# Scatters without the wait for their predecessor, and a loop for the routed tiles on four engines

## What was changed

Padding rows get a destination each out of 32 x 13 rows rather than 13. The scatter of a tile waits for its predecessor only from tile LATE - 7 on (the last seven routed tiles). Steps 16 to 139 become a loop of 31 passes of four steps on SyncE, GpSimd, VectorE and ScalarE; steps 140 to 151 stay written out there, and TensorE keeps the bounds of before in `B_WRITTEN_OUT`. In a loop a step's number is not known when the program is built, so its wait values come from registers, and `reach_alone` adds a semaphore increment. SyncE's stop until all scatters have landed, and the first loads of scattered rows (`yg`) for three tiles, move from step LATE + 2 to step LATE + 4.

```diff
--- before.py
+++ after.py
@@ -130,7 +130,7 @@
         table = nc.dram_tensor("table", [TABLE, ENTRY], U32, kind="Internal").ap()
         xn2_rows = nc.dram_tensor("xn2_rows", [TOKENS, CX], F32, kind="Internal").ap()
         res_rows = nc.dram_tensor("res_rows", [TOKENS, C], F32, kind="Internal").ap()
-        y_rows = nc.dram_tensor("y_rows", [2 * TOKENS + FILL, C], F32, kind="Internal").ap()
+        y_rows = nc.dram_tensor("y_rows", [2 * TOKENS + FILL_ROWS * FILL, C], F32, kind="Internal").ap()
 
 
 
@@ -315,7 +315,8 @@
         b_part, b_both, b_done = map(sem, ("b_part", "b_both", "b_done"))
 
         A_STEPS = dict(first=-1, loop_first=8, loop_end=8, end=BATCH + 5)
-        B_STEPS = (0, LATE + 8, LATE + 8, LATE + 8, ALL_TILES - 4, ALL_TILES + 5)
+        B_STEPS = (0, EARLY + 8, LATE - 4, LATE + 8, ALL_TILES - 4, ALL_TILES + 5)
+        B_WRITTEN_OUT = (0, LATE + 8, LATE + 8, LATE + 8, ALL_TILES - 4, ALL_TILES + 5)
 
         def batches(s, k):
 
@@ -324,9 +325,9 @@
         def a_steps(eng, step):
             run_steps(eng, step, **A_STEPS)
 
-        def b_steps(eng, step):
-
-            first, loop1, end1, loop2, end2, end = B_STEPS
+        def b_steps(eng, step, bounds=B_STEPS):
+
+            first, loop1, end1, loop2, end2, end = bounds
             run_steps(eng, lambda s: step(s, lambda k: s.number() is None or EARLY <= s.number() + k < LATE),
                       first, loop1, end1, loop2)
             run_steps(eng, lambda s: step(s, lambda k: s.number() is not None and s.number() + k < LATE),
@@ -519,11 +520,15 @@
                     else:
                         reach(sp, b_both, s.n(-2 - 4 - LATE + 1))
                     sp.dma_start(resg[:, slot, :], shared_rows(res_rows, s, -2)).then_inc(resg_in[slot], 16)
-                    if s.number() == LATE + 2:
+                if not routed(-2) and (s.number() is None or s.number() >= LATE + 4):
+                    if s.number() == LATE + 4:
                         for y in y_put:
                             sp.wait_ge(y, 16 * RT // 4)
-                    if not is_early(s, -2):
-                        sp.dma_start(yg[:, slot, :, :], routed_rows(s, -2)).then_inc(yg_in[slot], 16)
+                    for k in (-4, -3, -2) if s.number() == LATE + 4 else (-2,):
+                        if tiles(s, k):
+                            slot = s.slot(k, 4)
+                            reach(sp, b_both, s.n(k - 4 - LATE + 1))
+                            sp.dma_start(yg[:, slot, :, :], routed_rows(s, k)).then_inc(yg_in[slot], 16)
                 if is_early(s, -3):
                     slot = s.slot(-3, 4)
                     reach(sp, b_early, s.n(-3 + 1))
@@ -566,7 +571,7 @@
                                     pattern=[[-1, P]], channel_multiplier=1))
             pool.memset(zero_u, 0).then_inc(ids_made, 1)
             pool.wait_ge(ids_made, 1)
-            pool.iota(fill_i.rearrange("p (n e) -> p n e", e=ENTRY)[:, :, 1], [[1, FILL]], base=2 * TOKENS, channel_multiplier=0).then_inc(zero_made, 1)
+            pool.iota(fill_i.rearrange("p (n e) -> p n e", e=ENTRY)[:, :, 1], [[1, FILL]], base=2 * TOKENS, channel_multiplier=FILL).then_inc(zero_made, 1)
             link(pool.iota(head_i[:, :], [[1, 2 * HALF // PAIR], [0, PAIR // 2]], base=0, channel_multiplier=0))
             link(pool.memset(qs[:, :, :, :], 0.0))
             link(pool.iota(part_i[:, 0:1], [[0, 1]], base=0, channel_multiplier=1))
@@ -637,8 +642,9 @@
                 if tiles(s, -4) and routed(-4):
                     slot = s.slot(-4, 4)
 
-                    reach_alone(pool, pool_passed, (tile_dest_in[slot], s.dma(-4 - EARLY, 4)), (b_yo, s.n(-4 + 1)),
-                                (y_put[s.slot(-4 - 1, 4)], s.dma(-4 - 1 - EARLY, 4)))
+                    reach_alone(pool, pool_passed, (tile_dest_in[slot], s.dma(-4 - EARLY, 4)), (b_yo, s.n(-4 + 1)))
+                    if s.number() is not None and s.number() - 4 >= LATE - E + 1:
+                        reach(pool, y_put[s.slot(-4 - 1, 4)], s.dma(-4 - 1 - EARLY, 4))
                     pool.indirect_dma_start(y_rows, bass.IndirectOffsetOnAxis(ap=tile_dest[:, slot:slot + 1], axis=0),
                                             yo[:, slot, :], None).then_inc(y_put[slot], 16)
 
@@ -1342,7 +1348,7 @@
                 if tiles(s, -2):
                     transpose_hidden(s, -2)
 
-            b_steps(pe, step_b)
+            b_steps(pe, step_b, B_WRITTEN_OUT)
 
 
 
```

## The program it belongs to

```python
x = x + attention(layernorm(x))               # relu(q), relu(k); kv per piece, mixed by w_piece
t = tokens(x)                                 # (8192, 192)
xf = layernorm(t)
shared_out = (silu(xf @ Wg_s) * (xf @ Wu_s)) @ Wd_s            # hidden width 384
logits = xf @ W_router + expert_bias                            # 8 experts
top_vals, top_idx = top_k(logits, 2)
rw = softmax(top_vals)
out_e = (silu(xf @ Wg_r[e]) * (xf @ Wu_r[e])) @ Wd_r[e]        # for each expert e
routed_out = sum over the two chosen e of rw * out_e
out = t + shared_out + routed_out
```

## Baseline

| what | value |
|---|---|
| time, median of 3 runs | 1117.37 us (1117.01 to 1121.11) |
| the profiled execution: its own time | 1122.64 us |
| the profiled execution: its span | 1120.6 us |
| TensorE busy | 1049.4 us (94%), 8681 matmuls |
| VectorE / ScalarE / GpSimd busy | 836.3 / 602.9 / 619.0 us |
| mean granted TensorE clock | 0.975 of full speed |
| instruction queues (q8, q14) | 71 packets, 1.16 MB, and 64 packets, 0.52 MB |

### Its profile

The page is one execution under the profiler, slowest core; times in us unless marked ns, Lnnn a source line. Parts: engine busy times, 40 slices in busy tenths (PEclk is TensorE's granted clock), DMA queues, the critical chain, the costliest instruction groups (busy, mean ns, idle before and its releaser), DMA issues.

```text
span 1120.6 us, 30152 instructions
## 1 busy us (share of the span) xinstructions
PE 1049.4 (94%) x8681; PEld 924.9 (83%) x8681; DVE 836.3 (75%) x2253; ACT 602.9 (54%) x1442; POOL 619.0 (55%) x896
## 2 busy tenths in 40 slices
PE   2999999989999986999999999999999998999997
PEld 2667766767677755999999989999999988999996
DVE  4688998989999888766665656656665655898887
ACT  3888888878889863333333334433433333333442
POOL 3337888867888876355555556556556543442000
PEclk9999999999999986999999999999999999999998
DMA  2462232223322213222222222222222233776554
GB/s 69 106 168 78 78 93 74 69 72 86 89 66 83 80 58 109 80 70 71 71 72 71 73 66 71 72 67 71 68 67 75 68 69 121 204 210 185 164 167 119
DMA packets 143579, 105.09 MB, mean 94 GB/s; under 512 B 62610, under 2 KB 136148, under 8 KB 143444
## 3 DMA queue, kind: packets, MB, share of 16 engines
q1 hardware_dynamic: 124756, 67.99, 23.0%
q0 software_dynamic: 18688, 35.42, 10.5%
HBM read 62.90 MB, written 40.44 MB: 92 GB/s over the span
## 4 chain that ended last, share of the span: by engine, by line
PE 63%; DMA 21%; issue 9%; DVE 3%; ACT 2%; POOL 1%; POOLq 0%; SPq 0%; DVEq 0%; ACTq 0%
PE bank L1140 31%; DMA y_rows<-vx,hot_rank 19%; PE bank L1181 10%; PE bank L1308 9%; PE bank L1209 4%; PE bank L1319 3%; PE bank L1286 2%; DMA vx<-xn_rows,hot_rank 1%; PE bank L1149 1%; PE bank L1221 1%; ACT vx L1037 1%; PE bank L1150 1%; PE bank L1229 1%; PE bank L1230 1%; POOL y_rows L642 0%
## 5 line engine op out<-in xcount | busy, mean ns | idle before, releaser
L1119 ACT ACTIVATE oh<-bank 128x384 fp32r<-128x384 f32 x200 | 98.4, 492 | 320.4 <-PE bank L1319 320.4
L642 POOL DMA_INDIRECT y_rows<-vx,hot_rank x136 | 133.7, 983 | 157.6 <-DMA y_rows<-vx,hot_rank 98.7
L980 DVE TENSOR_TENSOR vx<-vx,bank 128x384 f32<-128x384 f32 x200 | 110.8, 554 | 120.0 <-ACT vx L1128 90.3
L1037 ACT ACTIVATE vx<-vs,piece 128x384 f32<-128x384 f32 x352 | 188.1, 607 | 9.6 <-PE bank L1181 9.5
L1308 PE MATMUL bank<-wd,oh 128*128 (+1 forms) x600 | 177.1, 349 | 2.3 <-DVE ol L956 2.3
L635 POOL DMA_INDIRECT vx<-xn_rows,hot_rank x136 | 130.9, 963 | 64.4 <-issue 38.4
L601 POOL DMA_INDIRECT table<-ids,place x128 | 127.2, 993 | 56.6 <-issue 32.2
L1140 PE MATMUL bank<-wa_h,xh 128*128 (+1 forms) x400 | 154.4, 386 | 2.4 <-issue 0.7
L611 POOL TENSOR_SCALAR vx<-vs,piece 128x384 f32<-128x384 f32 x160 | 116.1, 738 | 65.4 <-PE bank L1181 49.5
L956 DVE TENSOR_TENSOR ol<-bank,oh 128x384 fp32r<-128x384 f32 x200 | 111.5, 558 | 43.0 <-ACT oh L1119 40.8
L1128 ACT ACTIVATE vx<-bank 128x384 f32<-128x384 f32 x200 | 98.4, 492 | 79.3 <-PE bank L1140 79.3
(11 more groups left out here) (196 smaller groups left out, 2277.1 us busy)
## 6 DMA issues: line engine op xcount, KB each, us to landing
vx<-y_rows SPq DMA_DIRECT2D x56, 192.0 KB, 2.6
vx<-xn_rows SPq DMA_DIRECT2D x64, 128.0 KB, 2.3
xin<-in_x_dram SPq DMA_DIRECT2D x32, 192.0 KB, 2.5
res_rows<-res SPq DMA_DIRECT2D x32, 192.0 KB, 2.6
xn_rows<-xn SPq DMA_DIRECT2D x32, 192.0 KB
xin<-res_rows SPq DMA_DIRECT2D x64, 96.0 KB, 2.1
out_dram<-vx SPq DMA_DIRECT2D x56, 96.0 KB, 1.7
hot_rank<-table SPq DMA_DIRECT2D x272, 0.5 KB, 1.7
```

The costliest lines, as they stand in the source:

```text
L642: pool.indirect_dma_start(y_rows, bass.IndirectOffsetOnAxis(ap=tile_dest[:, slot:slot + 1], axis=0), yo[:, slot, :], None).then_inc(y_put[ ...
L1037: ins = act.activation(vx[:, :, i, :], vs[:, :, :], ACT.Copy, scale=piece[:, i:i + 1])
```

## On the chip

Run time went down by 2.5%.

The changed kernel takes 1090.81 us (median of 4 runs, 1088.68 to 1093.58) against 1119.24 us (4 runs, 1117.01 to 1122.1) before: a ratio of 0.9746, 95% interval 0.9708 to 0.9784, or 28.4 us less. The profiled execution took 1089.11 us, its span 1087.2 us (1120.6 us before). Of the 33.4 us between these two executions about 4 lie ahead of the routed tiles: the first scatter goes out at 480.56 us after and 484.78 us before.

What follows compares the result with a forecast made beforehand. TensorE was taken to bound the kernel from 480 us on. Of a gain of 16 us at least and 30 us at most, 23 us was taken: 1117.4 - 23 = 1094 us, range 1086 to 1112 us.

Steps and rivals of the forecast that it cites:

- TensorE binds, and the routed tiles hold time that it does not need: From 480 us TensorE bounds the kernel; the routed tiles hold about 30 us that its own work does not ask for.
- 30 us at most: Upper bound of the gain: 600 to 1000 us with TensorE's matmuls priced at the 0.150 us of 1000 to 1060 us.
- 16 us of plain idle time at least: Lower bound of the gain in the routed tiles: TensorE's plain idle time alone, if all of it goes.
- the 23 us: The gain taken as likeliest, between 16 and 30 us: 1117.4 - 23 = 1094 us.
- The wait makes gathers late: Routed tiles: GpSimd waits 96.5 us for scatters to land, its round about TensorE's 3.18 us; gathers end 11.2 us of idles.
- A round of 2.56 us without the wait: GpSimd's gather and scatter at 661.17 to 663.73 us, nothing to wait for; some 0.6 us per tile gained to catch up.
- The later seam: Loading late rows two steps later lets own-row loads out before the stop where TensorE idles 5.1 us of 70.
- Loops that need not slow TensorE: The loops add register waits and 31 edges on four engines; 1000 to 1060 us says such a loop need not slow TensorE.
- the strongest way to the other side: Each of 31 loop edges costs TensorE 1.5 us, 46 us in all, about 1140 us; slower by over 0.5%: chance 0.10.

## Afterwards

### Why the prediction was right, and which steps of it missed

The main cause is the wait of each scatter for its predecessor's landing. With that wait alone taken away (padding rows spread, as that needs) the kernel took 1091.23 us, as with the whole change (1090.81 us) and against 1117.64 us before; with the change complete but the wait put back it took 1120.89 us.

**TensorE binds, and the routed tiles hold time that it does not need: right.** Forecast were 30 us at most, from 0.150 us a matmul, and 16 us of plain idle time at least. After the change the 330 us from 600 to 930 us hold 2183 matmuls, 0.1512 us each. At that price the 2040 matmuls of before need 308.4 us and the 421 of the next 70 us need 63.6 us: 21.6 and 6.4 us too many, 28.0 us in all. All of it came back (28.4 us measured). The mis-sized term is the 23 us that was taken from between the bounds, with no reason given for this point; no idle time stayed. The 28.0 us nearly add up from the trace of before. Of the first 21.6, weight loads stood 11.2 us for gathers (the figure that the forecast took; the matmuls' own idle time there is 8.3 us) and 6.3 us, in 18 pieces, before gate and up. The stop at the seam is 5.1 us. The clock was at half, the 1.2 GHz level, for three times 3.4 us, which by estimate costs at most 5.1 us. That makes 27.7 us. After the change none of these rows is left, and the granted clock, 0.99 and 0.98 in these stretches before, is 1.00 in both.

**The wait makes gathers late because GpSimd's round is as long as TensorE's, and a delay is never made up: right, but the origin of the delays was not named.** Without the delays only half is told: GpSimd's median round of 3.19 us exceeds TensorE's 3.177 by under 2 us over its first 128 rounds. Counted in the timeline, 30 of these 128 rounds are over 3.3 us, and these 30 together lie 22.1 us above 3.19 us each. In 25 of the 30 a packet of program code begins within 2.4 us after the scatter's issue, in the other 98 rounds only in 13. The landing that such a scatter waits for then takes up to 4.3 us where the median is 2.4. With the change complete but the wait put back, 28 of 128 rounds are over 3.3 us and the kernel takes 1120.89 us; with TensorE a loop as well (expert 0 for all looped tiles), no code packet is left while the routed tiles run, 5 rounds are over 3.3 us, and it takes 1106.85 us.

Code packets are not the only origin. In the 53rd and the 106th round a gather goes out after 2.1 to 2.2 us of idle time, in every kernel here and without any code packet too. Before, TensorE's two longest stops for a gather (2.09 us at 664.07 us and 1.77 us at 841.94 us) come right behind these two rounds, and 3.4 us of half clock follow each. In the kernel without code packets stops of 1.77 and 1.70 us come right behind them too. There the usual round is 3.22 us against TensorE's 3.18, so these delays are not made up, and at the seam TensorE idles another 6.8 us. What a round of that length would cost without these two delays was not tried. In the changed kernel the same two rounds take 4.49 us, shorter rounds of 2.56 us follow, and TensorE does not idle. The changed kernel also still loads 29 packets of TensorE's code from 490 to 890 us, one scatter there took 4.3 us beside one, and that did not stop TensorE either.

The Trainium skill, on the page "DMA: Bandwidth & Descriptors", section "Anatomy of one DMA — SWDGE (gpsimd) path", says that the semaphore of such a DMA fires only when the last byte is confirmed landed, and gives about 2.0 us plus the bytes over 436 GB/s. For a scatter of 128 rows of 768 bytes that makes an estimate of 2.2 us; the trace's median of 2.4 us agrees nearly. The Trainium skill, on the same page, section "Queues, rings and completion order", says that each DMA engine takes turns between queues packet by packet; the late landings beside code packets fit with that, but no run here shows the turns themselves.

**A round of 2.56 us without the wait, so that GpSimd catches up: right.** It shows again after the change in the same size, in the loop (from 646.37 to 648.93 us), and the scatter's waits for VectorE's result are all of 1.0 us or less.

**The later seam, where SyncE stops two steps later until all scatters have landed, lets own-row loads out, and TensorE had idled 5.1 us there: wrong as a cause.** With this stop alone put back to where it was the kernel took 1089.7 us, and TensorE did not idle there. The stop at the seam hurt because GpSimd came to it late; with the wait put back and the later seam kept, TensorE idled 6.4 us in one piece nearby, now for VectorE.

**Loops that need not slow TensorE: right, and the strongest way to the other side did not come about.** That way assumed that TensorE loses 1.5 us at each loop edge; no run shows such a loss, and after the change TensorE is busy 330.00 of 330 us in the loop. Written out again, with the rest of the change, the kernel took 1090.53 us, so the loop neither costs nor brings time here. Under the wait the loop may have a price: with the change complete but the wait put back, GpSimd's median round is 3.22 us against 3.19 us before, and that kernel is 0.4% slower than before (interval 0.15% to 0.66%). The loop's part in this was not tried alone.

### What to carry to other kernels

An in-order engine whose round is just as long as the bound engine's has no reserve: each rare delay in it is kept until it becomes idle time of the bound engine. Look for a wait that puts a whole DMA landing into every round, and loosen it by one tile rather than seeking a faster transfer; here a wait for the scatter two tiles before (1088.98 us) was as good as none (1091.23 us). To size the gain, price the bound engine's instructions in a stretch where it runs undisturbed and apply that price to the disturbed ones.

### What the runs showed of the hardware

- Program code comes by the DMA engines and shows in the landings of other transfers. Written-out TensorE code comes as one packet of 16 KB about every 14 to 15 us (27 in 400 us before, 29 after, queue 8), that of the other engines as packets of 8 KB (25 in 400 us, queue 14); scatters beside them landed after up to 4.3 us, for a median of 2.4 us over all scatters. Making four engines a loop took queue 14's packets away, making TensorE one took queue 8's.
- In all eight kernels two rounds of GpSimd, always the 53rd and the 106th, had a gather that went out after 2.1 to 2.2 us of idle time where 0.30 us is usual (at 661.17 us before, at 645.11 us after); the releaser that the trace infers for it differs from kernel to kernel. They come at the same count of indirect DMAs, 106 apart, and not at the same time. What it is was not tried.
